# The last join of a mixture-of-experts layer by adding transfers instead of matmuls

## The edit

SyncE now loads only the first expert's row of every token (1 KB rows, every second one of `back`, 512 KB for a group), for all eight groups without a wait, into `zg` with eight buffers. GpSimd's queue then issues one transfer for each group that adds the second expert's rows onto them in SBUF, up to three groups ahead of its own arithmetic. The matmuls of the join are gone, and ScalarE and VectorE read the sum from SBUF instead of PSUM. `zg` keeps its size of 32 KB in each partition.

```diff
-        zg = s2("zg", [P, AHEAD_G, T, 2, D])
+        zg = s2("zg", [P, G, T, D])
...
         def joined(g, j):
-            return ps[:, 2 * (g % AHEAD_G) + j // 2, D * (j % 2):D * (j % 2) + D]
+            return zg[:, g, j, :]
+
+        rows_of = back.rearrange("(g p j k) i -> g k p j i", g=G, p=P, j=T, k=2)
...
-            pairs = back.rearrange("(g p x) i -> g p (x i)", p=P, x=2 * T)
             for s in s_back:
                 sp.wait_ge(s, NT // 4 * 16)
             for g in range(G):
-                if g >= AHEAD_G:
-                    sp.wait_ge(s_moe, g - AHEAD_G + 1)
-                sp.dma_start(zg[:, g % AHEAD_G, :, :, :].rearrange("p j k i -> p (j k i)"), pairs[g])\
-                  .then_inc(s_got[g % AHEAD_G], 16)
+                sp.dma_start(zg[:, g, :, :], rows_of[g, 0]).then_inc(s_got[g], 16)
             sp.wait_ge(s_out, G * 32)
...
+            def add_second(g):
+                pool.wait_ge(s_got[g], 16)
+                pool.dma_start(zg[:, g, :, :], rows_of[g, 1], accum_op=ALU.add).then_inc(s_moe[g], 16)
+
+            for g in range(3):
+                add_second(g)
             for g in range(G):
+                if g + 3 < G:
+                    add_second(g + 3)
                 pool.wait_ge(s_mss, g * T + T)
                 pool.tensor_tensor(mms[:, g, :], mss[:, g, :], epsv[:], ALU.add).then_inc(s_mms, 1)
                 pool.wait_ge(s_mms, g + 1)
...
             def mean_squares(g, r):
-                act.wait_ge(s_moe, g + 1)
+                act.wait_ge(s_moe[g], 16)
...
-            def join(g):
-                r = g % AHEAD_G
-                pe.wait_ge(s_got[r], g // AHEAD_G * 16 + 16)
-                if g >= AHEAD_G:
-                    pe.wait_ge(s_mt, g - AHEAD_G + 1)
-                elif g == 0:
-                    pe.wait_ge(s_z, NT)
-                for two in range(2):
-                    for k in range(2):
-                        mm = pe.matmul(ps[:, 2 * r + two, :], ident[:], zg[:, r, 2 * two:2 * two + 2, k, :],
-                                       start=(k == 0), stop=(k == 1))
-                mm.then_inc(s_moe, 1)
-
-            for g in range(G):
-                join(g)
```

More of the change, by code:

```diff
@@ L205, in program @@
                  "ylast order_t tiles zero padded wu wd split high low yin "
-                 "m_ps mT mT_low mup_ps mgate mu mhid mhT_ps mhT mhT_low wd_high wd_low mdown meta parts portion target z zfence moe "
+                 "m_ps mT mT_low mup_ps mgate mu mhid mhT_ps mhT mhT_low wd_high wd_low mdown meta parts portion target z zfence "
                  "mss mms mrms mt my out").split()
@@ L214, in program @@
          s_order_t, s_tiles, s_zero, s_padded, s_wu, s_wd, s_split, s_high, s_low, s_yin, s_m_ps, s_mT, s_mT_low, s_mup_ps,
-         s_mgate, s_mu, s_mhid, s_mhT_ps, s_mhT, s_mhT_low, s_wd_high, s_wd_low, s_mdown, s_meta, s_parts, s_portion, s_target, s_z, s_zfence, s_moe, s_mss, s_mms,
+         s_mgate, s_mu, s_mhid, s_mhT_ps, s_mhT, s_mhT_low, s_wd_high, s_wd_low, s_mdown, s_meta, s_parts, s_portion, s_target, s_z, s_zfence, s_mss, s_mms,
          s_mrms, s_mt, s_my, s_out) = (sems[name] for name in names)
         s_m = [sem(f"s_m{i}") for i in range(4)]
+        s_moe = [sem(f"s_moe{g}") for g in range(G)]
         s_back = [sem(f"s_back{i}") for i in range(4)]
-        s_got = [sem(f"s_got{i}") for i in range(AHEAD_G)]
+        s_got = [sem(f"s_got{g}") for g in range(G)]
         block = ctx.enter_context(nc.Block())
```

## The computation

```python
topw, topi = jax.lax.top_k(probs, K)          # K = 2 of E = 8 experts
g = jax.nn.silu(jnp.einsum('td,edh->eth', xt, ew1)) * jnp.einsum('td,edh->eth', xt, ew3)
eo = jnp.einsum('eth,ehd->ted', g, ew2)
sel = jnp.take_along_axis(eo, topi[:, :, None], axis=1)
moe_out = jnp.sum(topw[:, :, None] * sel, axis=1).reshape(b, s, d)
return rmsnorm(moe_out, moe_norm_w)
...
return dense_out + sparse_out
```

## The kernel as it stood

| | us |
|---|---|
| median of three executions | 1309.89 |
| profiled execution | 1305.38 |
| its span | 1303.5 |
| final join, from the first issue of a `zg` load (1257.27) to the end of the span | 46.2 |
| busy PE, VectorE, ScalarE, GpSimd over the span | 1165.7, 692.8, 452.8, 397.0 |

### Its profile

One profiled execution on the slowest core, in us unless ns is written; L12 is line 12 of the kernel. 1 busy time (PEld: TensorE's weight loads), 2 busy tenths in 40 slices (PEclk: granted clock), 3 DMA queues, 4 the chain that ended last, 5 costly groups with the idle time before them and its releaser, 6 DMA issues.

```text
span 1303.5 us, 23776 instructions
## 1 busy us (share of the span) xinstructions
PE 1165.7 (89%) x7760; PEld 895.4 (69%) x7761; DVE 692.8 (53%) x1646; ACT 452.8 (35%) x1011; POOL 397.0 (30%) x436
## 2 busy tenths in 40 slices
PE   3878999899989998999999899989995989999966
PEld 2556677677767776777677667767764868888842
DVE  3425734664376347535744563476445246666626
ACT  0413323332333243323332332333242445555523
POOL 1411413150315032302322150315031844444433
PEclk8979999899989998999899999989995989999988
DMA  7001000000000000001000000000031213333446
GB/s 284 1 1 33 14 21 16 32 33 0 16 32 33 0 16 32 33 0 32 16 33 16 32 16 16 16 0 33 0 157 70 70 58 117 122 120 120 129 167 235
DMA packets 38909, 70.82 MB, mean 54 GB/s; under 512 B 6173, under 2 KB 28512, under 8 KB 36960
## 3 DMA queue, kind: packets, MB, share of 16 engines
q1 hardware_dynamic: 27456, 46.19, 10.8%
q0 software_dynamic: 6672, 17.45, 3.6%
q10 hardware_dynamic: 4752, 6.82, 1.4%
HBM read 44.00 MB, written 27.48 MB: 55 GB/s over the span
## 4 chain that ended last, share of the span: by engine, by line
PE 75%; DVE 13%; ACT 6%; issue 4%; DMA 1%; POOL 1%; SPq 0%; POOLq 0%; DVEq 0%; ACTq 0%
PE ps L719 19%; PE ps L877 7%; PE ps L815 5%; PE ps L868 5%; PE ps L798 5%; PE ps L830 4%; PE ps L869 4%; PE ps L870 4%; PE ps L1015 3%; PE ps L1017 3%; PE ps L1016 3%; PE ps L1085 2%; PE ps L789 2%; PE ps L1040 2%; DVE scores L1155 2%
## 5 line engine op out<-in xcount | busy, mean ns | idle before, releaser
L1182 DVE SCALAR_TENSOR_TENSOR gate<-gate,ps 128x512 f32<-128x512 f32 x64 | 44.0, 688 | 182.0 <-ACT gate L576 182.0
L403 POOL TENSOR_TENSOR vare<-mv,epsv 128x4 f32<-128x4 f32 x24 | 4.8, 200 | 438.5 <-DVE mv L1134 438.5
L537 ACT ACTIVATE pT<-ps 128x512 f32<-128x512 f32 x128 | 76.5, 598 | 164.9 <-PE ps L815 164.9
L719 PE MATMUL ps<-nT,attnw 128*128 128x512 f32 x256 | 118.7, 613 | 6.8 <-ACT nT L542 6.8
L877 PE MATMUL ps<-w,hidT 128*128 128x256 f32 x512 | 124.0, 385 | 0.4 <-DVE hidT L1186 0.4
L1153 DVE TENSOR_REDUCE mx<-ps 128x16 f32<-128x1024 f32 x64 | 78.2, 1222 | 73.8 <-PE ps L798 73.6
L868 PE MATMUL ps<-hdT,w 128*128 128x512 f32 x256 | 109.7, 428 | 7.0 <-DVE hdT_low L1383 4.1
L422 POOL TENSOR_TENSOR kM<-kT,colv 128x512 f32<-128x512 f32 x64 | 66.0, 1041 | 156.9 <-DVE kT L1173 75.5
L815 PE MATMUL ps<-ident,probs 128*128 128x128 f32 x512 | 82.8, 285 | 29.8 <-ACT pT L537 12.4
L530 ACT ACTIVATE probs<-scores 128x1024 f32<-128x1024 f32 x64 | 67.7, 1057 | 119.9 <-DVE scores L1155 119.9
L877 PEld LDWEIGHTS ps<-w,hidT 128*128 128x128 f32 x512 | 94.2, 190 | 14.4 <-DVE hidT L1186 0.8
(11 more groups left out here) (163 smaller groups left out, 2389.2 us busy)
## 6 DMA issues: line engine op xcount, KB each, us to landing
m<-sent SPq DMA_DIRECT2D x72, 130.0 KB, 2.1
xT<-in_x SPq DMA_DIRECT2D x32, 256.0 KB, 4.1
zg<-back SPq DMA_DIRECT2D x8, 1024.0 KB, 6.3
wu_whole<-in_ew SPq DMA_DIRECT2D x1, 4096.0 KB, 12.9
my<-y_mid SPq DMA_DIRECT2D x32, 128.0 KB, 2.3
out<-my ACTq DMA_DIRECT2D x16, 252.0 KB
y_mid<-y SPq DMA_DIRECT2D x7, 512.0 KB, 2.9
attnw<-in_attn_w ACTq DMA_DIRECT2D x1, 2048.0 KB, 11.2
```

What stands on the lines that cost most here:

```text
L537: act.activation(pT[:, c, :], ps[:, 2, :], ACT.Copy).then_inc(s_pT_a, 1)
L719: mm = pe.matmul(dst, left(c), right(c), start=(c == 0), stop=(c == chunks - 1))
```

## A guess before measuring

PE was taken to bind the join, with DMA close behind. At double price 2 + 12 + 24 + 9 = 47 us after 1257.3 gave 1304, plus a 12 us tail 1316; with about 1.7 taken, the forecast was 1318 us, range 1304 to 1330.

## Measured

The edit cost 1.0% of the run time.

The changed kernel took 1323.16 us (median of four, 1319.83 to 1324.40), beside 1310.37 us before: a ratio of 1.010, with a 95% interval of 1.0079 to 1.0121. It is slower by some 13 us. The profiled execution took 1319.83 us, with a span of 1318.0 us.

A forecast was written before the change was run, and what follows sets the result against it.

The forecast's parts named there:

- PE's block: In the join, 64 matmuls running as one block of 29.53 us after the first load lands, forecast to leave the path.
- a single price: Adding transfers priced like loads, 12 us: the last addition lands at 1292, where PE ends today, and nothing is gained.
- The bounds: Engine time of the eight adding transfers: 12 us priced like a load, 24 us with two reads each, estimated.
- The sum: Time from 1257.3 us to the last addition: start 2, first loads 12, adding transfers 24, stores 9, together 47 us.
- double price: Adding transfers at two reads each, 24 us: last addition at 1304, end after the 12 us tail at 1316.
- the price of 1.7: Price of an adding transfer taken for the forecast, between single price (12 us) and double price (24 us).
- first loads: At the start of the join, the eight plain loads of first rows, forecast to cost 12 us of all engines.
- stores in between: Some six of eight stores, competing for the DMA engines before the last addition: 9 us of 12 us for all stores.
- the end behind it: After the last addition, the last group's squares, scaling, addition and store: a tail of about 12 us.
- The rivals: Experiments' other causes for the join's loss: transfer form (1 KB rows, GpSimd's queue), three-group lead, SBUF arithmetic or stores; no chances given.

## Afterwards

### Why the prediction was right, and where its sum was off

**The main cause.** The changed kernel took 1323.16 us where the kernel before took 1310.37, and the price of adding in the DMA engines is what made the loss. With the same transfers in the same queue, but the add taken out, the kernel took 1309.6 us, and 1309.06 us with padded buffer rows, ratios to the kernel before of 0.999 and 0.9997. With the add, 4.19 MB took 26.1 us of all 16 DMA engines; without it 11.1 and 11.7 us.

**What of it is the add itself.** Taking out the add also let GpSimd's queue move four rows in one packet, 1,152 packets instead of 4,224. With the add kept but its source in one piece of 4 KB for each partition, so in 1,152 packets too, the price fell from 26.1 to 21.4 us of all engines and the time to 1319.73 us. So of the 14.4 us between 26.1 and 11.7, some 9.7 are the add at equal packets, and some 4.7 its smaller packets. At equal packets the kernel with the add is 10.7 us slower than the one without (1319.73 against 1309.06). That is not the add's engine time alone: the large adding packets also kept the last plain load waiting for 27.56 us, so how the 13 us divide between the add and its packets stays open. The intervals of the two adding kernels overlap as well.

**That PE's block goes off the path.** It was said that 29.53 us of matmuls would leave the path and that dependent transfers would take their place. That was so. What this freed is less than the block: with no second rows at all, so without PE's block and without half of the loads, the kernel took 1296.89 us, some 12 to 14 us less than before. With all the bytes still moved, but neither added by PE nor by the DMA engines, it took 1309.6 us, as before. So removing the block by itself gained nothing, because other work lay close behind it: the transfers, and VectorE. In the run with no second rows VectorE, which takes 1.67 us to scale a group and 1.22 us to add the dense part, was busy for 22.08 of 24 us.

**That at a single price nothing would be gained.** It was said that if an addition cost no more than a load, the last one would land where PE ended and the time would stay. The time bears this out in the two runs without the add: their joins took 46.8 and 46.9 us, against 46.2 with PE. The reason given is only half of it. Their last rows landed 31.5 and 31.4 us after the first issue, some 3 us before PE's end of 34.4, and VectorE held the join, in the run with padded rows busy for 15.79 of 16 us in the middle of it.

**That an adding transfer costs up to twice a load.** The bounds were 12 and 24 us, and 1.7 was taken. It measured 26.1 us, above the upper bound, beside 14.5 us for the loads of as many rows in the same run (1.8 times). At equal packets, between runs, it was 21.4 against 11.7 and 11.1 us (1.8 and 1.9 times). So the ratio was near the forecast; what was too small is the price of a plain load that it multiplies, put at 12 us. The Trainium skill (Collectives: The Full Stack, "The bandwidth ceiling") says that an add needs two source reads and gives a measured ratio of 1.93 for it; the ratios here agree, at 1.8 to 1.9. The runs here show the price, and that it goes mostly with the bytes; that the second read is the reason, no run here shows by itself.

**The sum.** At double price the last addition was put at 47 us after the first issue (2 us to start and the terms below), and at the price of 1.7 that was taken at 43.4. It landed at 43.3, and ScalarE read it at 44.4. That the forecast's sum met it is luck, for its terms missed in opposite ways:

| until ScalarE reads the last sum, us of all engines | predicted at double price | measured |
|---|---|---|
| first loads | 12 | 14.5 |
| adding transfers | 24 | 26.1 |
| stores in between | 9 | 4.8 |
| the end behind it | 12 | 13.7 |

The first three measured terms come to 45.4, a little above 44.4, because packets overlap. The term that was off most is the one on the stores: it was said that six of eight would be done by then, and only 1.42 of 4.13 MB were. The queue of stores from 1259.9 to 1304.3 us in the changed kernel:

```profile
q10 hardware_dynamic: 1431, 1.42, 10.9%
```

The first sums came at 1275.31, 15.4 us after the join began and 11.1 us after the first adding transfer was issued, so the stores began late. What they did not take from the adds they took at the end: from 1304 us on, 2.78 MB were still to be stored. At 217 GB/s that is 12.8 us, and it is this backlog that ends the kernel: VectorE was done at 1310.84, the last packet of a store at 1317.2. Seen from the stores, their first packet moved 27.7 us after the join began instead of 19.9, and from there to their last packet it took 29.6 us instead of 25.7, for they shared engines with the adds. Together the join grew by 11.9 us, 10.0 of it ahead of the reading of the last sum and 1.9 behind. The sum at 1.7 gives a growth of 9.2 us (43.4 and 12, less 46.2), and 8 was forecast; of what that sum lacks, 1.0 us lies between the landing at 43.3 and ScalarE's reading at 44.4, and 1.7 us in the end behind it.

An average over all 16 engines also hides where the last sum waited. The stores use nine of them. Seven engines had done their part of the last adding transfer by 1297.15 us, nine only by 1303.23. With all eight adding transfers issued first no store moved before 1296.80, and the last of them ended on all engines between 1297.09 and 1299.10. So beside the price of the adds the stores held the last sum back: the 1.42 MB stored by then are 6.5 us at the 217 GB/s of stores alone, an estimate that fits the 6.1 us between the seven and the nine.

**The rivals.** Issuing all eight adding transfers first left 1321.27 us. The last plain load then landed 19.72 us after its issue, beside the adds of earlier groups, and the arithmetic on GpSimd, now behind all eight issues, let VectorE start only at 1291.08 instead of 1278.56. So that form does not help; a deeper lead without the late start was not measured. Loading 1 KB rows into PE's join took 1313.95 us, so small rows and split loads cost that kernel about 4 us, not 13.

### What to carry to other kernels

A sum made by the DMA engines isn't free: price an adding transfer at about twice the engine time of a plain one, and add it to all else that these engines do in that stage. Before moving work from an engine that binds by a little, measure the stage with the work left out: here that gave some 12 to 14 us at most, and the second rows took some 26 us back, about half for moving them and half for adding them (1296.89, 1309.6 and 1323.16 us). Where an adding transfer is used all the same, let its source lie in long pieces, which took its engine time from 26.1 to 21.4 us, and watch that plain loads of small rows beside it do not starve. And count transfers that use only some of the engines on those engines, not as a share of all.

### What the runs showed of the hardware

- A plain transfer on GpSimd's queue merged four rows of 1 KB, 2 KB apart in DRAM, into one packet, even with 16 bytes between the rows in SBUF (1,152 packets); SyncE's queue moved rows of the same form in 4,224 packets, and so did the adding transfer on GpSimd's queue. GpSimd took 1,254 ns to issue an adding transfer, 794 ns for a plain one and 898 ns for an adding one with a source in 4 KB pieces.
- Two queues with work for the same engines moved nearly the same number of packets, whatever their size: 192 of 4 KB for the adding transfers, 190 of 1 KB for the plain loads, from 1279 to 1283 us of the run with the source in 4 KB pieces. With 1 KB in both, from 1276 to 1283 us of the changed kernel, they were 853 and 820.
- The stores run at a flat 217 GB/s with a share of 0.61, and at the end of the join nothing else is in their way, so it is their own rate. They are 63 rows high. The DMA view of the changed kernel from 1304 us on, stores alone:

```profile
GB/s 217 217 217 217 217 217 217 219 214 217 217 214 222 214 217 214 222 214 219 211 219 217 217 217 214 222 214 217 217 217 217 217 217 217 219 184 123 41 0 0
...
q10 hardware_dynamic: 2811, 2.78, 56.1%
```

The Trainium skill (DMA: Bandwidth & Descriptors, "Why a DMA increments its semaphore by 16 and not by 1") says that a transfer uses the largest number of engines up to 16 that divides its slowest dimension, which is 9 for 63 rows. The trace agrees: 217 GB/s over 9 engines is 24 GB/s for each, and 399 GB/s at full share over 16 is 25. The packets agree too: the 16 stores have 4,176, which is 252 rows and 9 small packets of 4 bytes for each, while the eight first loads have 4,224, which is 512 rows and 16 small ones for each. No run here changed the stores' shape, so how much of the tail this costs stays open.
